# A graph attention layer with splines, then a graph perceptron: transfers in two bands of partitions, spline weights kept turned, columns spread by stride-0 operands, and one subtraction on another engine

### Which function is being tuned?

```python
def L0(h, W, a, base_w, spline_w, row, col):
    HW = h @ W                                     # 1250x512 @ 512x512
    s, t = HW @ a[:512, 0], HW @ a[512:, 0]
    e = leaky_relu(s[row] + t[col], 0.2)
    ex = exp(e - segment_max(e, row)[row])
    att = ex / segment_sum(ex, row)[row]
    agg = segment_sum(att[:, None] * h[col], row)
    basis = b_splines(agg, grid)                   # cubic, 8 coefficients a feature
    return silu(agg) @ base_w.T + einsum('nip,oip->no', basis, spline_w)

def L1(x, src, dst, W1, b1, W2, b2, gamma, beta):
    h = segment_sum(x[src], dst) + x
    h = relu(h @ W1 + b1) @ W2 + b2
    h = (h - mean(h, 0)) * rsqrt(var(h, 0) + 1e-5) * gamma + beta
    return h + x

x = layernorm(x + L0(x, ...))
out = layernorm(x + L1(x, ...))
```

### What does the change do?

- x is loaded, and the output stored, in two transfers each, of partitions 0 to 111 and 112 to 124, in place of one of 125 partitions.
- A column is spread by TensorE alone: it is the stationary operand, read with stride 0 along its free dimension, against the identity. The diagonals that VectorE made are gone.
- In the first pass of the spline stage VectorE copies the turned weights of steps 10 to 35 from PSUM to SBUF, over raw weights that are used up. The second pass begins with those 26 steps, whose parts ScalarE and VectorE make from the copies in SBUF; the other 10 come last, turned as before, from raw weights that are loaded again.
- The first round of softmax rows comes before the last round of maxima, and the low parts of the first x tiles after them.
- The low parts of the hidden activations are made by VectorE.

```diff
@@ -51,17 +51,27 @@
...
 EPS = 1e-5
+BANDS = ((0, 112), (112, P))
 HALF = J // 2
...
-DUO_ORDER = [(it, k) for first in (0, 2)
-             for it, k in [(first, SILU)] + [(first + i, k) for i in range(2) for k in range(PAIRS)]]
-DUOS = len(DUO_ORDER)
+IT_ORDER = (0, 1, 2, 3, 1, 2, 3, 0)
+DUO_ORDER = ([(0, SILU)] + [(it, k) for it in (0, 1) for k in range(PAIRS)] +
+             [(2, SILU)] + [(it, k) for it in (2, 3) for k in range(PAIRS)] +
+             [(2, SILU)] + [(it, k) for it in (1, 2, 3) for k in range(PAIRS)] +
+             [(0, SILU)] + [(0, k) for k in range(PAIRS)])
+DUOS = len(DUO_ORDER) // 2
 STEP_ORDER = [s for it, k in DUO_ORDER
...
+FIRST_KEPT = 2 + NS
+KEPT = STEPS - FIRST_KEPT
+TURNED = tuple(range(STEPS)) + tuple(range(STEPS + KEPT, 2 * STEPS))
 CODES = J * BW * CB
...
@@ -454,11 +462,9 @@
...
-        def diagonal(dve, diag, col, p, tiles):
...
-            eye = ident[0:p, 0:p].rearrange("p (o c) -> p o c", o=1).broadcast_to([p, tiles, p])
-            val = col.rearrange("p (t o) -> p t o", o=1).broadcast_to([p, tiles, p])
-            return dve.tensor_tensor(diag, eye, val, ALU.mult)
+        def spread(pe, out, column, rows):
...
+            return pe.matmul(out, column.broadcast_to([rows, P]), ident[0:rows, 0:rows], start=True, stop=True)
@@ -490,26 +496,42 @@
...
-            return raws[it].rearrange("p t (i c) -> p c t i", c=NS)[:, c, :, :]
+            return raws[3 if q >= STEPS else it].rearrange("p t (i c) -> p c t i", c=NS)[:, c, :, :]
...
+        def kept_weight(q):
...
+            if q >= STEPS:
+                q = STEP_ORDER.index(STEP_ORDER[q])
+            it, c = STEP_ORDER[q]
+            if c == SILU:
+                return bases[it - 2][:, :, :].rearrange("p t i -> p (t i)")
+            return raws[it - 1].rearrange("p t (c i) -> p (t c) i", i=F)[:, c, :]
...
+        def is_turned(q):
+            return q in TURNED
...
+        def turned_count(q):
...
+            return sum(t <= q for t in TURNED)
         def turned_weight(q):
-            return ps[:, 5 + q % 2, :]
+            return ps[:, 5 + q % 2, :] if is_turned(q) else kept_weight(q)
@@ -529,7 +551,9 @@
...
             sp.dma_start(a_row[:, :], a0.rearrange("n o -> o n")).then_inc(a_in, 16)
-            sp.dma_start(x_f[:, :, :], x.rearrange("(j p) f -> p j f", p=P)).then_inc(x_in, 16)
+            xv = x.rearrange("(j p) f -> p j f", p=P)
+            for lo, hi in BANDS:
+                sp.dma_start(x_f[lo:hi, :, :], xv[lo:hi, :, :]).then_inc(x_in, 16)
             for i, v in enumerate((b1, b2, gamma, beta)):
@@ -543,6 +567,7 @@
...
+            sp.wait_ge(last_turned, len(ROUNDS))
             sp.wait_ge(zm_row, 1)
@@ -551,6 +576,11 @@
...
+            sp.wait_ge(w_turned, STEPS)
+            sp.dma_start(raws[3][:, :, :], sw[:, :, 0:1024]).then_inc(reload_in, 16)
+            sp.wait_ge(w_lo, STEPS + 2)
+            for it in range(2):
+                sp.dma_start(bases[it][:, :, :], bw[:, :, it * 128:(it + 1) * 128]).then_inc(reload_in, 16)
             sp.wait_ge(cubed, 2 * FT * PAIRS)
@@ -560,8 +590,9 @@
...
                     sp.wait_ge(last_ready, 1)
-                sp.dma_start(ov[:, lo:hi, :], x_f[:, lo:hi, :]).then_inc(stored, 16)
-            sp.wait_ge(stored, 16 * len(OUT_GROUPS))
+                for p, e in BANDS:
+                    sp.dma_start(ov[p:e, lo:hi, :], x_f[p:e, lo:hi, :]).then_inc(stored, 16)
+            sp.wait_ge(stored, 16 * len(OUT_GROUPS) * len(BANDS))
@@ -592,17 +623,8 @@
...
-            def hidden_low(c, t):
-                pool.wait_ge(a1_hi, c * FT + t + 1)
-                at_least(pool, m2_sum, c)
-                pool.tensor_tensor(a1l[:, t, :], a1[:, t, :], a1h[:, t, :].bitcast(F32),
-                                   ALU.subtract).then_inc(a1_lo, 1)
...
                 split_x1(pool, j, x1_lo)
-            for c in range(CH):
-                for t in range(FT):
-                    hidden_low(c, t)
...
@@ -693,8 +715,8 @@
...
+            take_largest(0)
             take_last(0)
-            take_largest(0)
             take_last(1)
...
@@ -774,13 +796,16 @@
...
             def weight_high(q):
-                act.wait_ge(w_turned, q + 1)
+                if is_turned(q):
+                    act.wait_ge(w_turned, turned_count(q))
+                else:
+                    act.wait_ge(w_kept, KEPT)
                 at_least(act, step_used, q - 1)
...
                 if is_silu(d):
-                    act.wait_ge(silu_ready, d // DUOS * FT // 2 + DUO_ORDER[d % DUOS][0] // 2 + 1)
+                    act.wait_ge(silu_ready, sum(k == SILU for _, k in DUO_ORDER[:d + 1]))
                 else:
...
@@ -1011,21 +1036,14 @@
...
                     weight_sum(k - WEIGH_AT)
-                if k == WEIGH_AT + 2 * FT:
-                    dve.wait_ge(wa_ready, 2 * FT)
-                    for i in range(2):
-                        diagonal(dve, dga[:, i, :, :], wa[:, i, :], 128, FT).then_inc(dga_ready, 1)
                 if SUM_AT <= k < SUM_AT + 4 * J and (k - SUM_AT) % 2 == 0:
...
                     dve.tensor_scalar(flag[:, :], ps[0:1, 3, 0:1], 1.0, None, ALU.min).then_inc(flag_ready, 1)
-                if k == T_ROW_AT[0] - 2:
-                    dve.wait_ge(st_ready, 2 * J)
-                    diagonal(dve, dgn[:, :, :], st[:, 1, :], P, J).then_inc(dgn_ready, 1)
-                if k == S_ROW_AT[0] - 2:
-                    dve.wait_ge(side_ready, side("t_row", len(ROUNDS) - 1) + 1)
-                    diagonal(dve, dgn[:, :, :], st[:, 0, :], P, J).then_inc(dgn_ready, 1)
+                if k == SUM_AT + 2 * J:
+                    dve.wait_ge(st_ready, J)
+                    dve.tensor_scalar(tl[:, :], st[:, 1, :], SLOPE, None, ALU.mult).then_inc(slopes, 1)
                 for g, (at, apart) in enumerate(LARGEST_AT):
@@ -1085,21 +1103,10 @@
...
                 dve.tensor_tensor(mx[:, lo:hi], mx[:, lo:hi], st[:, 0, lo:hi], ALU.add).then_inc(mx_step, 1)
-                dve.wait_ge(mx_step, 2 * r + 2)
-                if r == 0:
-                    dve.wait_ge(side_ready, side("s_row", len(ROUNDS) - 1) + 1)
-                diagonal(dve, dgn[:, lo:hi, :], mx[:, lo:hi], P, hi - lo).then_inc(zm_step, 1)
...
-            largest_z(0)
-            largest_z(1)
-            largest_z(2)
...
-            for j in range(EARLY_X):
-                x_low_part(j)
@@ -1114,6 +1121,11 @@
...
+            largest_z(0)
+            largest_z(1)
+            softmax_rows(0)
+            largest_z(2)
...
@@ -1169,8 +1181,8 @@
...
-            dve.tensor_scalar(tl[:, :], st[:, 1, :], SLOPE, None, ALU.mult).then_inc(slopes, 1)
-            softmax_rows(0)
+            for j in range(EARLY_X):
+                x_low_part(j)
             pipeline(CH * J, (2, merge), (1, low_part), (2, weigh),
@@ -1214,6 +1226,11 @@
...
+            def keep_weight(q):
...
+                if FIRST_KEPT <= q < STEPS:
+                    dve.tensor_copy(kept_weight(q), turned_weight(q)).then_inc(w_kept, 1)
@@ -1264,8 +1281,9 @@
...
             pipeline(2 * DUOS, (0, first_half_added), (0, lambda d: weight_low(2 * d + 1)), (2, cube),
-                     (1, skip_first(basis_low)), (2, fold),
+                     (0, lambda d: keep_weight(2 * d + 1)), (1, skip_first(basis_low)), (2, fold),
                      (0, lambda d: weight_low(2 * d + 2) if d < 2 * DUOS - 1 else None), (2, part_pair),
+                     (0, lambda d: keep_weight(2 * d + 2)),
                      (0, lambda d: between_steps(2 * d)), (6, next_position),
@@ -1297,11 +1315,20 @@
...
+            def hidden_low(c, t):
+                dve.wait_ge(a1_hi, c * FT + t + 1)
+                at_least(dve, m2_sum, c * FT)
+                dve.tensor_tensor(a1l[:, t, :], a1[:, t, :], a1h[:, t, :].bitcast(F32),
+                                  ALU.subtract).then_inc(a1_lo, 1)
...
             for c in range(CH):
+                if c:
+                    for t in range(FT):
+                        hidden_low(c - 1, t)
                 with dve.If(general != 0):
@@ -1317,6 +1344,8 @@
...
                     batch_stats(c - 1, range(FT))
+            for t in range(FT):
+                hidden_low(CH - 1, t)
@@ -1394,18 +1423,17 @@
...
                 side_free("w", i)
-                pe.wait_ge(dga_ready, i + 1)
-                pe.matmul(ps[0:P, side_bank("w", i), :], ones[:, 0:P],
-                          dga[:, i, :, :].rearrange("p t c -> p (t c)"), start=True, stop=True)\
-                  .then_inc(side_ready, 1)
...
-            def spread_round(name, r):
...
-                lo, hi = ROUNDS[r]
+                pe.wait_ge(wa_ready, (i + 1) * FT)
+                for t in range(FT):
+                    last = spread(pe, ps[0:P, side_bank("w", i), t * 128:(t + 1) * 128], wa[:, i, t:t + 1], 128)
+                last.then_inc(side_ready, 1)
...
+            def spread_round(name, r, column):
...
                 side_free(name, r)
```

(89 more changed lines are left out.)

### Where does the old version spend its time?

One profiled execution on the slowest core, in us unless ns is written; L12 is line 12 of the kernel. 1 busy time (PEld: TensorE's weight loads), 2 busy tenths in 40 slices (PEclk: granted clock), 3 DMA queues, 4 the chain that ended last, 5 costly groups with the idle time before them and its releaser, 6 DMA issues.

```text
span 650.7 us, 7872 instructions
## 1 busy us (share of the span) xinstructions
PE 566.4 (87%) x2833; PEld 463.6 (71%) x2833; DVE 460.1 (71%) x1005; ACT 397.8 (61%) x574; POOL 20.0 (3%) x39
## 2 busy tenths in 40 slices
PE   5677787499999499999999999999999999999630
PEld 2333453289999378888888788888888889999630
DVE  6899998877876478869986799868787640202390
ACT  0345755657666988688777787787863446253450
POOL 1000000000000000000000000000000102020100
PEclk9766966689999989999999999999999999999975
DMA  4200000520000700000000000000002200000013
GB/s 149 86 1 0 2 2 1 214 79 1 1 1 1 289 2 1 0 1 2 1 1 1 0 2 1 0 2 2 0 1 64 65 2 1 1 1 0 1 43 114
DMA packets 10667, 18.41 MB, mean 28 GB/s; under 512 B 2324, under 2 KB 4542, under 8 KB 10627
## 3 DMA queue, kind: packets, MB, share of 16 engines
q1 hardware_dynamic: 10627, 17.89, 7.9%
HBM read 15.33 MB, written 2.56 MB: 27 GB/s over the span
## 4 chain that ended last, share of the span: by engine, by line
PE 65%; DVE 15%; issue 8%; DMA 4%; ACT 3%; POOL 1%; SPq 0%; POOLq 0%; ACTq 0%; DVEq 0%
PE ps L1567 13%; PE ps L1569 13%; PE ps L1568 13%; PE ps L1542 5%; DMA x_f<-in_x 4%; PE ps L1532 3%; PE ps L1534 3%; DVE oh_key L1004 3%; PE ps L1533 3%; DVE oh_src L998 2%; PE ps L1602 2%; PE ps L1603 2%; DVE covered L437 2%; DVE weighed L993 2%; PE ps L1424 2%
## 5 line engine op out<-in xcount | busy, mean ns | idle before, releaser
L1567 PE MATMUL ps<-wh,bh 128*125 128x512 f32 x360 | 149.1, 414 | 10.3 <-DVE wl L1215 7.5
L1569 PE MATMUL ps<-wh,bl 128*125 128x512 f32 x360 | 142.8, 397 | 0.0
L1568 PE MATMUL ps<-wl,bh 128*125 128x512 f32 x360 | 142.4, 396 | 0.0
L1215 DVE TENSOR_TENSOR wl<-ps,wh 128x512 fp32r<-128x512 f32 x72 | 49.5, 688 | 51.2 <-ACT wh L779 51.0
L779 ACT ACTIVATE wh<-ps 128x512 fp32r<-128x512 f32 x72 | 43.0, 598 | 69.1 <-PE ps L1569 67.5
L1567 PEld LDWEIGHTS ps<-wh,bh 128*125 128x125 f32 x360 | 67.5, 187 | 24.5 <-DVE wl L1215 7.9
L1424 PE MATMUL ps<-oh_key,oh_src 125*128 125x230 f16 (+24 forms) x315 | 65.3, 314 | 22.4 <-DVE oh_key L1004 21.4
L1569 PEld LDWEIGHTS ps<-wh,bl 128*125 128x125 f32 x360 | 67.2, 187 | 17.1
L1568 PEld LDWEIGHTS ps<-wl,bh 128*125 128x125 f32 x360 | 67.4, 187 | 13.5
L1424 PEld LDWEIGHTS ps<-oh_key,oh_src 125*128 125x128 f16 x315 | 27.4, 112 | 56.7 <-DVE oh_key L1004 47.0
L1220 DVE TENSOR_TENSOR bl<-duo,bh 128x1250 fp32r<-128x1250 f32 x36 | 52.4, 1455 | 1.8 <-ACT bh L787 1.8
(11 more groups left out here) (173 smaller groups left out, 1038.2 us busy)
## 6 DMA issues: line engine op xcount, KB each, us to landing
raw<-in_L_gnn_spline_w SPq DMA_DIRECT2D x4, 2048.0 KB, 10.5
x_f<-in_x SPq DMA_DIRECT2D x1, 2500.0 KB
out<-x_f SPq DMA_DIRECT2D x2, 750.0 KB
w_st<-in_L_gnn_W SPq DMA_DIRECT2D x1, 1024.0 KB, 6.0
base<-in_L_gnn_base_w SPq DMA_DIRECT2D x4, 256.0 KB, 11.5
w1f<-in_L_gnn_W SPq DMA_DIRECT2D x1, 1024.0 KB, 5.2
w2f<-in_L_gnn_W SPq DMA_DIRECT2D x1, 1024.0 KB, 5.2
out<-x_f SPq DMA_DIRECT2D x2, 500.0 KB
```

Of the source, the lines that this page charges most:

```text
L1567: pe.matmul(o, high, wh[q % 2][:, :], start=start, stop=False)
L1568: pe.matmul(o, high, wl[q % 2][:, :], start=False, stop=False)
L1569: last = pe.matmul(o, low, wh[q % 2][:, :], start=False, stop=stop)
```

### How long did it take before?

| what | before |
|---|---|
| median of 3 runs | 651.88 us (651.67 to 652.98) |
| the profiled execution, its own time | 652.48 us |
| its span in the profile | 650.7 us |
| TensorE (PE) busy, share of the span | 566.4 us, 87% |
| VectorE (DVE) | 460.1 us, 71% |
| ScalarE (ACT) | 397.8 us, 61% |
| GpSimd (POOL) | 20.0 us, 3% |
| VectorE's low part of a turned weight, 128x512 from PSUM | 688 ns, x72 |
| ScalarE's high part of it | 598 ns, x72 |
| transfers: load of x | 2500 KB, on the chain for 26.03 us |
| load of one spline weight block, 128 partitions | 2048 KB, median 10.5 us to landing |
| highest rate in a fortieth of the span (loads of 128 partitions) | 289 GB/s, DMA busy 7 tenths |

### Did it help?

The edit saved 4.0% of the run time.

The changed kernel takes 626.08 us (median of 4 runs, 625.81 to 627.14) against 652.18 us for the kernel before beside it (4 runs, 651.67 to 652.98): ratio 0.9602, 95% interval 0.9585 to 0.9618, or 26.1 us less. Its profiled execution has a span of 625.4 us.

A forecast was written before the change was run, and what follows sets the result against it. It took VectorE to bound the counting stage, TensorE the spline stage, and a store to end the span, with no engine computing for 16.0 us. Terms -10 -1 -7 -6 -1 = -25 gave 627 us, range 618 to 637.

The forecast's parts named there:

- The drain: End of the kernel, 16.0 us with no engine computing and DMA share 0.33: -10 us in the forecast sum.
- The case for slower: Copies make VectorE and ScalarE limit both passes (+20), 13-partition band drains no sooner, front gains 7: about 664 us; slower 0.04.
- The early x: Start of the kernel: the early load of x blocks VectorE little, -1 us.
- The counting stage: Bound by VectorE; diagonals leave it, low parts of x go behind the softmax rows: -5 to -8, say -7 us.
- The spline stage: Bound by TensorE: 26 second-pass steps lose transposes, -11.4 us; VectorE's copies cost +3 and +2; net -6.
- the +2: Second spline pass: VectorE, working 23.0 of 25 us from 385, will hold back TensorE, costing 2 us.
- The low parts of the activations: Last chunk's chain: 1.09 us each on GpSimd take about 0.6 on VectorE, -1 us.

### Why was the prediction right?

The forecast was 627 us (618 to 637), faster by 25; measured were 626.08 us and 26.1 us less. The main cause is the transfers: the stores of 125 partitions drained slowly, at a DMA busy share of 0.33 and 126 GB/s, and those of 112 and 13 at 1.00 and 305 GB/s. With the bands of 112 and 13 alone the kernel took 639.76 us against 652.66, 12.9 us less. The other parts alone gave 8.0 us (26 turned weights of the first pass kept for the second), 3.9 (columns spread by TensorE alone, with the new order around the softmax rows) and 0.7 (low parts of the activations on VectorE). The four add up to 25.5 of 26.1 us. The first of them alone is known to 1.4 us either way, so no interaction shows.

**The drain: forecast -10, measured -11.3.** The reading was that ScalarE's last work ended 16.0 us ahead of the end while the DMA engines were 0.33 busy at 126 GB/s. In the changed kernel they are 1.00 busy at 305 GB/s and the drain takes 4.7 us. That the cause is the number of partitions, and not that two transfers are under way, was shown by storing the output in bands of 63 and 62 partitions: 664.18 us, with a drain of 28.7 us at a share of 0.12 to 0.24 for most of it. The -10 in the sum was the author's estimate, and no run shows it as it stands: in its place the runs showed 11.3 us less in the changed kernel and 11.4 less with the bands alone (16.0 to 4.6). The case for slower had the band of 13 partitions drain no sooner than the store before; it held nothing up, as both bands had landed 4.7 us after the last work. Why the share follows the number of partitions was not shown.

**The early x: forecast -1, measured -1.2.** VectorE had waited 1.5 us for x.

**The counting stage: forecast -7, too large.** The sum took each piece off VectorE's chain at its full length: diagonals of 1.2 + 2.7 + 1.2 us and 1.8 us of low parts of x. TensorE was said to have idle time for the spreads that replace the diagonals. The spreads without the other parts gave 3.9 us, and the same 3.9 us with the order around the softmax rows left as it was. The step that failed is the tail of the stage, behind VectorE's last code for the counts. Ahead of it the forecast held: in the changed kernel that code starts at 107.1 us in place of 112.2, 1.1 of it owed to x, and so 4.0 where the diagonals made there were put at 3.9. From there to the first product of the aggregation it takes 15.3 us in place of 16.0, a gain of 0.7 where 1.2 for the last diagonals and 1.8 for the low parts were taken off. With the spreads alone the tail takes 14.5 us, in the old order 14.3. There the chain hangs on ScalarE's penalties and copy of the counts (2.7 us) and on TensorE, so that its spreads are no longer free: ten turns and the spreads, 5.8 us in the old order, and four turns and the first spreads in the new. These last took 2.0 us with the spreads alone, at a mean granted clock of 0.73 of full speed, and 2.9 us in the changed kernel, at 0.50. In the whole kernel the first spline product starts 6.7 us earlier, 1.2 of them from x, where the forecast had 8.

**The spline stage: forecast -6 (-11.4, +3, +2), measured -6.7 in the changed kernel.** That 26 steps of the second pass lose their transposes is the gain, and TensorE is the limit, as forecast. The two costs came out near their size, but in part by luck. The first pass grew by 2.9 us where 3 were forecast as the price of VectorE's copies. With the kept weights alone it grew by only 1.6, and the kernel was 8.0 us faster: 26 copies of 0.69 us (17.8 us) went for the most part into time in which VectorE had waited for ScalarE, 28.5 us before and 16.6 with the copies. The other 1.3 us of the changed kernel lie at the head of the pass, ahead of the first copy, and are not the copies' price. There TensorE waits 6 us for the low part of a weight (5.9 in the changed kernel, 6.0 with the kept weights alone), and the granted clock falls to 0.50 for a while. The windows view around it shows kept weights alone, then the changed kernel, then the kernel in which only the low parts of the activations moved and the spline stage is as before:

```profile
226.00:229.40 3.40, 0.00 (x0) 0.00 (x0) 0.95 (x3) 3.40 (x6) 0.00 (x0) 0.50 0.53 181
229.50:232.00 2.50, 2.50 (x6) 1.94 (x7) 2.50 (x2) 2.50 (x4) 0.00 (x0) 0.50 0.00 0
232.50:235.50 3.00, 3.00 (x16) 2.48 (x15) 2.36 (x4) 2.12 (x4) 0.00 (x0) 0.99 0.03 5
```

```profile
216.50:221.00 4.50, 0.00 (x0) 0.00 (x0) 2.41 (x4) 4.47 (x7) 0.00 (x0) 1.00 0.90 337
222.20:228.00 5.80, 5.80 (x16) 4.60 (x17) 5.37 (x6) 4.73 (x7) 0.00 (x0) 0.50 0.00 0
228.50:231.50 3.00, 3.00 (x17) 2.49 (x16) 1.70 (x2) 2.33 (x3) 0.00 (x0) 1.00 0.00 0
```

```profile
222.00:226.50 4.50, 0.00 (x0) 0.00 (x0) 2.55 (x4) 4.47 (x7) 0.00 (x0) 1.00 0.93 350
227.80:233.50 5.70, 5.70 (x16) 4.51 (x17) 5.42 (x6) 4.78 (x7) 0.00 (x0) 0.50 0.01 3
234.00:237.00 3.00, 3.00 (x17) 2.48 (x16) 1.51 (x2) 2.14 (x3) 0.00 (x0) 1.00 0.00 0
```

With the kept weights alone the clock falls early in the wait, and TensorE works about 3.1 us at 0.50. In the changed kernel it is still at 1.00 until shortly before the work resumes, and TensorE works 6.0 us at 0.50. The 2.9 us more, at half speed, are worth about 1.5 us (an estimate from these rows), which covers the 1.3. The third kernel has the same 6 us and no copies, and its first pass takes 152.3 us. In the four other traces with an unchanged spline stage, besides that of the kernel before with 151.3, it takes 150.8 to 151.2. So the copies cost 1.6 to 2.1 us (154.2 less 152.3 is 1.9), and the rest of the 2.9 is where the fall of the clock happened to lie. Why it lies differently is open.

The second pass lost 9.6 us where 9.4 were forecast. The reason given for the +2 was that VectorE, busy 23.0 of 25 us from 385, would hold back TensorE there. It does not: in the changed kernel TensorE works all of the 20 us from 384. Of the 1.8 us that are missing from 11.4, 1.0 is lost in the first 9.4 us of the pass, where VectorE is busy throughout and TensorE waits 0.9 us for its addition of x. Windows, then that wait, of the changed kernel:

```profile
364.70:374.10 9.40, 8.38 (x34) 6.21 (x35) 9.40 (x14) 6.51 (x9) 0.00 (x0) 1.00 0.20 58
...
384.00:404.00 20.00, 20.00 (x88) 15.97 (x87) 19.80 (x26) 17.85 (x23) 0.00 (x0) 1.00 0.00 1
```

```profile
PE ps L1602 <- DVE x_f L1243: 0.9, 1, 0.9
```

**The low parts of the activations: forecast -1, measured -1.0 in the stretch and 0.7 in the time of that part alone.** Only in the last chunk does TensorE wait for them, 1.3 us before and 0.6 after.

The strongest case for slower, VectorE and ScalarE as the limit in both spline passes, did not come about: in the first pass, with the kept weights alone, VectorE is full from 300 to 340 us, and TensorE loses 1.05 us in these 40.

### What carries over to other kernels?

Read the last window of the profile: if no engine works and the DMA share is a small fraction, look at the number of partitions of the transfer before its size. Stores of 125 partitions cost 11 us here, 112 + 13 gave it back, and 63 + 62 cost 11.5 more than 125. Price work that is added to an engine by what that engine waits for in the same stretch, not by its length: 17.8 us of copies cost about 2. Work taken off an engine is worth its length only until the next engine's chain is the longest, so near the end of a stage look at the other chains before adding up. Where a stage differs by a microsecond between two kernels, look at how much it differs between kernels that do not change it.

### What was not expected of the hardware?

With the kept weights alone ScalarE's high part of a weight took 624 ns from SBUF and 600 ns from PSUM (medians), VectorE's low part 692 against 691 ns: keeping the tile in SBUF made neither cheaper, so the gain is TensorE's transposes alone. The durations recorded for VectorE's codes (oh_key, 125x380) differ from trace to trace: the median is 305 ns in the kernel before and 349 in the one with the kept weights alone, whose counting stage is the same, while the last of them starts at 112.2 and 113.0 us. A sum of busy times over them is thus not to be compared between two kernels.
